# A graph-network kernel: the first of seven neighbour-sum passes by spread, scatter and linear read

## The diff under test

The field scatter and the gathers of pass 0 are replaced. Source, destination, type and weights are loaded straight into SBUF, and the ranking is the first work. The input stage leaves `support` in `acc` in SBUF, and `relu(layernorm(x))` goes to DRAM until it is read back during pass 0. Then each edge's row of `support[dst]` is made on TensorE: VectorE makes one-hot matrices by dst, TensorE transposes them, VectorE copies them to SBUF, TensorE multiplies them with the tile of `acc`, and VectorE adds the product to the edge's ring slot. ScalarE multiplies a finished row by its edge weight, and GpSimd scatters whole rows of 1056 bytes (256 features, dst, src, weight, padding) to DRAM in src order. The degree counts run inside the same loop. Pass 0 then reads that array linearly through SyncE's queue, eight chunks in one DMA; GpSimd copies index and weight out of the rows, and ScalarE makes the keys. In passes 1 and 6 ScalarE multiplies the gathered rows in the ring by the weight, and the one-hot matrices come from one compare for eight steps. COLS is 784 and ROW is 264. The core of the diff, cut:

```diff
...
-        by_srcD = dram("by_srcD", [TAB * P, FIELDS])
+        by_src = dram("by_src", [COLS * P, ROW])
...
+            def sorted_rows(i, ks):
+                for k in ks:
+                    if not (isinstance(i, int) and i < 1):
+                        sums_done = sp.value_load(free_row[1][:, ds(GROUP * LAP * (i - 1) + GROUP * (k + 1) - 1, 1)],
+                                                  min_val=1, max_val=2 * GROUPS)
+                        sp.wait_ge(half_sums, 2 * LAP + sums_done)
+                        sp.wait_ge(fields_out, 2 * (LAP * (i - 1) + k + 1))
+                    at = P * GROUP * (LAP * i + k)
+                    sp.dma_start(ring[:, GROUP * k:GROUP * (k + 1), :],
+                                 (by_src[at:at + P * GROUP] if isinstance(i, int) else by_src[ds(at, P * GROUP)]).rearrange(
+                                     "(j p) f -> p j f", p=P)).then_inc(sorted_in[k], 16)
+            sp.wait_ge(tile_in, 16 * 8)
+            for k in range(LAP):
+                sp.wait_ge(sorted_out[k], 16 * GROUP * groups_of[k])
+            sorted_rows(0, range(LAP))
+            with sp.Fori(1, CHUNK_GROUPS // LAP // 2) as i:
+                sorted_rows(i, range(LAP))
+            sp.wait_ge(psem("degrees"), 1)
+            for b in range(2):
+                sp.wait_ge(IN.store[b], 16 * TABLE_TILES[b])
+            sp.dma_start(keep[:, :, :], hD.rearrange("(t p) d -> p t d", p=P)).then_inc(h_in, 16)
+            with sp.Fori(CHUNK_GROUPS // LAP // 2, CHUNK_GROUPS // LAP) as i:
+                sorted_rows(i, range(LAP))
+            sorted_rows(CHUNK_GROUPS // LAP, range(CHUNK_GROUPS % LAP))
...
+            def support(t, i, b):
+                act.wait_ge(IN.t.sem, IN.t.at("prod", t))
+                nc.scalar.copy(acc[:, ds(t, 1), :], ps_M[:, b:b + 1, 0:D]).then_inc(IN.s.sem, 1)
...
+                def scale(i, k):
+                    act.wait_ge(gathered[k], 16 * GROUP * ((l - 1) * groups_of[k] + i + 1))
+                    for j in range(GROUP * k, GROUP * (k + 1)):
+                        ins = nc.scalar.activation(ring[:, j, 0:D], ring[:, j, 0:D], ACT.Copy,
+                                                   scale=weight[:, ds(GROUP * LAP * i + j, 1)])
+                    ins.then_inc(arrived, 1)
...
+            def clear_slots(i, k):
+                if not (isinstance(i, int) and i < 1):
+                    act.wait_ge(sorted_out[k], 16 * GROUP * i)
+                nc.scalar.copy(ring[:, GROUP * k:GROUP * (k + 1), 0:D], wide(zeros).to_broadcast([P, GROUP, D]))
+                nc.scalar.copy(ring[:, GROUP * k:GROUP * (k + 1), D:D + FIELDS],
+                               record[:, ds(GROUP * (LAP * i + k), GROUP), :]).then_inc(slots_ready, 1)
+
+            def finish_rows(i, k):
+                at = GROUP * (LAP * i + k)
+                halves = act.value_load(free_row[0][:, ds(at + GROUP - 1, 1)], min_val=1, max_val=2 * GROUPS)
+                act.wait_ge(row_added, HALF * halves)
+                for j in range(GROUP):
+                    slot = GROUP * k + j
+                    nc.scalar.activation(ring[:, slot, 0:D], ring[:, slot, 0:D], ACT.Copy,
+                                         scale=record_row[:, ds(FIELDS * (at + j) + 2, 1)])
+                nc.scalar.copy(stage[:, GROUP * k:GROUP * (k + 1)], rank_i[:, ds(at, GROUP)]).then_inc(rows_final, 1)
+
+            def finish_lap(i, ks):
+                for k in ks:
+                    finish_rows(i, k)
+                    if not (isinstance(i, int) and LAP * i + k + 3 >= CHUNK_GROUPS):
+                        clear_slots(i if k < 1 else i + 1, (k + 3) % LAP)
...
+            def src_keys(g):
+                need = act.value_load(need_row[1][:, ds(GROUP * g + GROUP - 1, 1)], min_val=1, max_val=CHUNK_GROUPS)
+                act.wait_ge(fields_out, 2 * need)
+                act.load(key_slots, slot_row[1][:, ds(GROUP * g, GROUP)])
+                act.load(key_tiles, tile_row[1][:, ds(GROUP * g, GROUP)])
+                for j in range(GROUP):
+                    slot = act.snap(key_slots[j], min_val=0, max_val=LAP * GROUP - 1)
+                    t = act.snap(key_tiles[j], min_val=0, max_val=TILES - 1)
+                    ins = nc.scalar.activation(S_key[:, ds(GROUP * g + j, 1)], ring_row[:, ds(ROW * slot + D + 1, 1)],
+                                               ACT.Identity, bias=neg_base[:, ds(t, 1)])
+                ins.then_inc(keys_ready, 1)
...
-            def body(i):
-                for h in range(2):
-                    if not isinstance(i, int):
-                        pool.wait_ge(sorted_out[h], 16 * (SORT_SLOTS // 2) * i)
-                    n, at = SORT_SLOTS // 2, SORT_SLOTS * i + SORT_SLOTS // 2 * h
-                    nc.gpsimd.tensor_copy(sort_stage[:, n * h:n * (h + 1)], rank_i[:, ds(at, n)]
-                                          ).then_inc(sort_staged, 1)
-                    nc.gpsimd.tensor_copy(rec_stage[:, n * h:n * (h + 1), :], record[:, ds(at, n), :]
-                                          ).then_inc(sort_staged, 1)
-                    pool.wait_ge(sort_staged, 4 * i + 2 * h + 2)
+                nc.gpsimd.indirect_dma_start(
+                    out=raw_step[:, i, :], out_offset=None, in_=dstD,
+                    in_offset=bass.IndirectOffsetOnAxis(ap=step_chunk[0][:, i:i + 1], axis=0)).then_inc(gath, 16)
+            pool.wait_ge(cells_turned, 6)
+            nc.gpsimd.memset(ring[:, :, D:ROW], 0.0).then_inc(ring_tail, 1)
+
+
+            def put_rows(i, ks):
+                for k in ks:
+                    pool.wait_ge(rows_final, LAP * i + k + 1)
                     pool.sem_inc(passed, 1)
-                    for j in range(h * SORT_SLOTS // 2, (h + 1) * SORT_SLOTS // 2):
+                    for j in range(GROUP):
+                        slot = GROUP * k + j
                         nc.gpsimd.indirect_dma_start(
-                            out=by_srcD, out_offset=bass.IndirectOffsetOnAxis(ap=sort_stage[:, j:j + 1], axis=0),
-                            in_=rec_stage[:, j, :], in_offset=None).then_inc(sorted_out[h], 16)
-            pool.wait_ge(psem("records"), 1)
-            body(0)
...
+                            out=by_src, out_offset=bass.IndirectOffsetOnAxis(ap=stage[:, slot:slot + 1], axis=0),
+                            in_=ring[:, slot, :], in_offset=None).then_inc(sorted_out[k], 16)
+            with pool.Fori(0, CHUNK_GROUPS // LAP) as i:
+                put_rows(i, range(LAP))
+            put_rows(CHUNK_GROUPS // LAP, range(CHUNK_GROUPS % LAP))
+
+
+            def copy_fields(i, ks):
+                for k in ks:
+                    pool.wait_ge(sorted_in[k], 16 * (i + 1))
+                    for to, f in ((S_idx, 0), (S_w, 2)):
+                        nc.gpsimd.tensor_copy(to[:, ds(GROUP * (LAP * i + k), GROUP)],
+                                              ring[:, GROUP * k:GROUP * (k + 1), D + f]).then_inc(fields_out, 1)
...
-            gathers(tables[0], 0, stored(IN))
...
+            def compare(to, index, n, values):
+                return nc.vector.tensor_tensor(
+                    to, index.rearrange("p (o e) -> p o e", o=1).to_broadcast([P, GROUP, n]),
+                    values.rearrange("p (j o) -> p j o", o=1).to_broadcast([P, GROUP, n]), ALU.is_equal)
+
+            def row_hot(g, k):
+                if not (isinstance(g, int) and g < 2):
+                    dve.wait_ge(hots_turned, 2 * (g - 1))
+                compare(onehot[:, GROUP * k:GROUP * (k + 1), :], iota_ps, P, D_key[:, ds(GROUP * g, GROUP)]
+                        ).then_inc(row_hots, 1)
+
+            def count(g):
+                if not (isinstance(g, int) and g < 1):
+                    dve.wait_ge(hist_used, g)
+                for v, (hi, lo) in enumerate(((src_hi, src_lo), (dst_hi, dst_lo))):
+                    compare(lo_hot[:, v], iota[:, :], P, lo[:, ds(GROUP * g, GROUP)])
+                    ins = compare(hi_hot[:, v], iota[:, 0:TILES], TILES, hi[:, ds(GROUP * g, GROUP)])
+                ins.then_inc(hist_hots, 1)
+
+            def expand(g, k):
+                starts = isinstance(g, int) and g < 1
+                if not (isinstance(g, int) and g == GROUPS - 1):
+                    row_hot(g + 1, 1 - k)
+                dve.load(slots_r, slot_row[0][:, ds(GROUP * g, GROUP)])
+                need = dve.value_load(need_row[0][:, ds(GROUP * g + GROUP - 1, 1)], min_val=1, max_val=CHUNK_GROUPS)
+                slots = [dve.snap(slot, min_val=0, max_val=LAP * GROUP - 1) for slot in slots_r]
+                for h in range(2):
+                    dve.wait_ge(hots_turned, 2 * g + h + 1)
+                    if not starts:
+                        dve.wait_ge(row_halves, 2 * (g - 1) + h + 1)
+                    nc.vector.tensor_copy(turned_hot[:, h, :], hot_T[h][:, :]).then_inc(turned_out, 1)
+                if not (isinstance(g, int) and g >= CHUNK_GROUPS):
+                    count(g)
```

(174 more changed lines are left out.)

477 lines of the change are left out of this document (204 added, 273 removed).

## The program it belongs to

```python
def _segment_sum(src, seg, n):
    return jax.ops.segment_sum(src, seg, n)
...
h = relu(layernorm(x))                                        # layer 0: two hops
support = h @ weight
h1 = segment_sum(edge_weight[:, None] * support[dst], src, n)    # pass 0
h2 = segment_sum(edge_weight[:, None] * h1[dst], src, n)         # pass 1
x = x + relu(hop_w[0] * h1 + hop_w[1] * h2 + h)
...
agg = segment_sum(h[src], dst, n) * inv_deg                   # layer 1: three times, passes 2 to 4
...
h = segment_sum((dinv[src] * dinv[dst])[:, None] * h[dst], src, n)   # layer 2: pass 5
...
msg = all_msg[rel_type, src] * norm * gate                    # layer 3: pass 6
agg = segment_sum(msg, dst, n)
```

## The kernel as it stood

| what | value |
|---|---|
| time, median of three | 9481.0 us (9479.83 to 9482.94) |
| the profiled execution's own time | 9479.66 us |
| its span in the profile | 9477.9 us |
| granted TensorE clock, mean | 0.77 |
| TensorE busy | 5358.2 us (57%) |
| VectorE busy | 4918.3 us (52%) |
| ScalarE busy | 830.5 us (9%) |
| GpSimd busy | 6153.7 us (65%) |

### One profiled run, no edit

One profiled execution on the slowest core, in us unless ns is written; L12 is line 12 of the kernel. 1 busy time (PEld: TensorE's weight loads), 2 busy tenths in 40 slices (PEclk: granted clock), 3 DMA queues, 4 the chain that ended last, 5 costly groups with the idle time before them and its releaser, 6 DMA issues. The chain is left out here.

```text
span 9477.9 us, 108965 instructions
## 1 busy us (share of the span) xinstructions
PE 5358.2 (57%) x18518; PEld 3863.4 (41%) x18519; DVE 4918.3 (52%) x11393; ACT 830.5 (9%) x2505; POOL 6153.7 (65%) x6608
## 2 busy tenths in 40 slices
PE   4341015665555555556555565554465579985565
PEld 3221014443444444444444444443344444444444
DVE  6951026666566654544455445546544443346666
ACT  0010000000000030001100020000100024430000
POOL 1877767776777747776677757776677720027776
PEclk9555557777777788878888888887677789997777
DMA  0010013333333343333333333333333333333333
GB/s 27 1 35 22 1 41 105 105 105 118 104 105 105 105 133 105 105 105 100 105 105 105 105 100 105 105 105 106 108 105 105 105 125 135 135 126 105 105 105 116
DMA packets 489175, 909.92 MB, mean 96 GB/s; under 512 B 133216, under 2 KB 312465, under 8 KB 489030
## 3 DMA queue, kind: packets, MB, share of 16 engines
q0 software_dynamic: 289408, 723.22, 26.7%
q1 hardware_dynamic: 188112, 177.76, 5.8%
q10 hardware_dynamic: 11574, 8.03, 0.3%
HBM read 752.80 MB, written 157.36 MB: 96 GB/s over the span
## 5 line engine op out<-in xcount | busy, mean ns | idle before, releaser
L1359 PE MATMUL ps_sum<-ring,onehot 128*128 x11648 | 3922.2, 509 | 3020.3 <-SPq L414 2541.2
L788 POOL DMA_INDIRECT ring<-table,stage x4704 | 4450.3, 946 | 1508.3 <-issue 1368.4
L1359 PEld LDWEIGHTS ps_sum<-ring,onehot 128*128 128x128 f32 x11648 | 2991.4, 264 | 3950.6 <-issue 3342.5
L1111 DVE TENSOR_TENSOR acc<-acc,ps_sum 128x256 f32 x4992 | 2098.6, 420 | 2717.0 <-PE ps_sum L1359 2118.5
L762 POOL DMA_INDIRECT by_srcD<-ring,acc x784 | 815.8, 1041 | 264.2 <-issue 241.7
L788 POOL DMA_INDIRECT ring<-rel_table,stage x784 | 741.4, 946 | 280.3 <-issue 268.4
L803 POOL COPY acc<-zeros 128x256 f32 (+1 forms) x245 | 103.7, 424 | 1012.0 <-ACT nh L683 707.5
L1305 PE MATMUL ps_sum<-ring,nhT 128*128 128x512 f32 x1568 | 712.0, 597 | 0.6 <-PEq L83 0.2
L1097 DVE TENSOR_SCALAR onehot<-ps_M,early 128x128 f32<-128x128 f32 x1664 | 549.0, 402 | 18.5 <-issue 17.2
L1111 DVE TENSOR_TENSOR keep<-keep,ps_sum 128x256 f32 x832 | 349.7, 420 | 367.4 <-PE ps_sum L1359 268.4
L1305 PE MATMUL ps_M<-W,nhT 128*128 128x256 f32 x1372 | 419.4, 433 | 105.3 <-DVE nt L1060 97.2
(11 more groups left out here) (169 smaller groups left out, 2510.3 us busy)
## 6 DMA issues: line engine op xcount, KB each, us to landing
rel_table<-onehot SPq DMA_DIRECT2D x392, 256.0 KB, 2.1
ring<-table,stage POOLq DMA_INDIRECT x4704
table<-nt SPq DMA_DIRECT2D x245, 128.0 KB, 1.7
by_srcD<-ring,acc POOLq DMA_INDIRECT x784, 2.3
ring<-rel_table,stage POOLq DMA_INDIRECT x784
nx<-in_x_dram SPq DMA_DIRECT2D x96, 128.0 KB, 2.1
table<-acc SPq DMA_DIRECT2D x1, 6272.0 KB, 19.9
x1D<-ny SPq DMA_DIRECT2D x49, 128.0 KB, 1.9
```

The source lines that it names most:

```text
L788: nc.gpsimd.indirect_dma_start(out=ring[:, slot, :], out_offset=None, in_=table, in_offset=bass.IndirectOffsetOnAxis(ap=stage[:, slot:slot ...
L1111: nc.vector.tensor_tensor(a, a, ps_sum[:, j:j + 1, :], ALU.add).then_inc(added, 1)
L1359: ins = nc.tensor.matmul(ps_sum[:, j:j + 1, :], onehot[:, GROUP * (k % 2) + j, :], ring[:, ds(slot, 1), :], start=True, stop=True)
```

## Expected

GpSimd was taken to bound where the change acts, with three engines nearly tied in the new row-making. 400 + 1150 + 25 + 655 = 2230 against 2330 us: 100 us won, so 9385 us, range 9240 to 9570.

## Timing with the edit

Run time went down by 1.6%.

| | before | after |
|---|---|---|
| time, median of four | 9480.4 us | 9327.4 us (9324.7 to 9329.6) |
| the profiled execution's own time | 9479.66 us | 9329.61 us |
| span in the profile | 9477.9 us | 9327.8 us |
| granted TensorE clock, mean | 0.77 | 0.811 |
| GpSimd busy | 6153.7 us | 5430.6 us |

The ratio is 0.9838, 95% interval 0.9821 to 0.9855: 153 us faster, against 95 forecast.

A forecast was written before the change was run, and what follows sets the result against it.

The forecast's parts named there:

- GpSimd's issue time: Gathers of pass 0 before: 946 ns busy plus 291 ns "issue" each, 1.237 us, so 784 make about 970 us.
- The spread: Making and scattering the rows, 104 groups: VectorE 11 us, TensorE some 10, scatters 10.9, nearly tied; 1150 us.
- preparation: Sort and input stage ahead of the row-making, no longer hidden: input stage 170 us, row-making starting near 400 us.
- the linear pass: Pass 0 read linearly: TensorE 5.4 us a group, VectorE 3.4 + 1.2 plus gaps; 6.3 with waits, 655 us.
- the step between spread and pass: Between the last row scatters and pass 0: 25 us to drain and start reading.
- its first pass: Pass 0 of the kernel before: gathers running from 1360 to 2330 us.
- a scatter of whole rows: GpSimd's scatters while rows are made: about 1.36 us each, 10.9 us a group of eight.
- The eight adds: VectorE's additions of products to ring slots, per group while rows are made: 3.4 us.
- such a ring: Row-making's transposes, copies, products, adds wait for each other: 13.5 us a group, 1400 us, time 9630; slower overall 0.24.
- TensorE's cost of a product: TensorE's products, taken from the kernel before: 16 x 0.337 = 5.4 us a group.
- The weighted passes: Two later passes: ScalarE's scaling hides behind GpSimd and adds only a few us each.

## Review

### Why the prediction came out right, and which terms were off

The prediction said 9385 us, 95 faster; measured were 9327 us, 153 faster. The events came in the forecast order and GpSimd's issue time was the right cause, but several terms and one reason were wrong, and the errors partly cancelled. The spread, in which each edge's row is made and scattered, took 79 us more than its term; preparation took 67 us less, the linear pass 44 less, the step between spread and pass 10 less, and the kernel before ended its first pass 16 us later than assumed. Together that is 58 us in favour of the change. The 79 us of the spread alone would have left a gain of 16 us; that the forecast stayed this near to the measurement is luck.

**The main cause.** The kernel is faster because the first of seven passes no longer pays GpSimd's issue time. As gathers the pass took 990 us, 1.24 us for each of 784 indirect DMAs; as linear reads of eight chunks each it takes 611 us, 379 less. With the same rows in the same order brought by indirect DMAs again, and nothing else changed but a small addition of indices on GpSimd (0.24 us a group), the kernel took 9873 us, 545 more, and was 4% slower than the kernel before. What comes ahead of the pass is a loss: its first rows can be read 221 us later than the first gather used to start (1577 against 1356 us), because sort, input stage and row scatter now follow each other. 379 - 221 = 158 us, of which 8 are given back later.

**The scatter was not removed, only widened.** The prediction let a scatter of whole rows cost what the field scatter cost, about 1.36 us each beside a busy VectorE. That held: 835 us busy and 225 us of "issue" for 784 are 1.35 us each, and undisturbed ones take 0.97 + 0.30 us for 1056 bytes a row, where those of 12 bytes took 0.96 + 0.30. So the change removes one GpSimd pass and not two.

**Preparation and input stage** were put at 400 us; the spread started at 333. The input stage took 131 us between its first and last statistics, where 170 were assumed. With the scatter beside it, it had taken 220; VectorE's waits for its input tiles fell from 130 to 45 us.

**The spread** was put at 1150 us, 11 us a group, with VectorE, TensorE and GpSimd nearly tied by their own work; it took 1229, 11.8 us a group. The reason given was wrong: by busy time none of the engines was full, VectorE with 921 us of those 1229, GpSimd with 823, TensorE with 753. Two orders of nearly the same length set the pace, and both held a wait that the sum had left out. One is VectorE's own: one-hot, 1.1 us on average in which it waits for its own register loads, copies, count compares, adds, 11.4 us in all. The eight adds also take 4.36 us from first to last, where 3.4 were counted. The other is a ring of waits: VectorE copies the transposed one-hots, TensorE multiplies for 5.4 to 6.6 us, VectorE adds the second half, makes the next one-hot, waits the same 1.1 us for its register loads, and copies again. Where the products took 5.4 us a group took 11.4, where they took 6.6 it took 12.4, and the two kinds took turns.

With all degree counts left out (3.6 us of VectorE's work a group) the time fell by only 20 to 26 us, since the ring stayed; with TensorE's count products alone left out it did not fall at all. With the register loads moved behind the copies, and every count kept, it fell by 140 us, to 9187 us. The prediction had named such a ring as the strongest way to the slower side, but at 13.5 us a group. It was right in kind, and shorter than feared, because the transposes and half of the adds lie beside it.

**The linear pass** was put at 655 us, 6.3 a group; from the first field copy to the end it took 605, 5.8 a group. By the trace of the kernel after VectorE's own sequence bounds it: one compare of 1.22 us and eight adds in 4.35 us follow each other in a group of 5.45 us, and in the 510 us from 1640 to 2150 its adds wait for products 2 us. No run took work out of this pass to confirm that. The prediction took TensorE's cost of a product from the kernel before, in whose sums TensorE waits for rows: 509 ns a matmul record, and in this very pass 526 at a granted clock of 0.76. In the linear pass the clock was 0.98 and a record lasted 398 ns.

**The weighted passes**, two later ones in which ScalarE now scales the gathered rows, were said to hide that behind GpSimd at a few us each. That held for the sum of all that comes after pass 0: 8 us lost in all.

### What to carry to other kernels

Where every indirect DMA costs its issuer some 1.25 us, as here for rows of 12, 1024 and 1056 bytes, count the indirect DMAs and not the bytes: permuting data once with a scatter that had to be done anyway turns a later gather into linear reads. When work that was hidden beside a long queue is put in series, add up the ring of waits through the engines beside each engine's own order, gaps included, and try the counterpart: a busy engine whose work can be taken away with little effect is not the only bound. Look then for what both orders share; here that was a gap of 1.1 us. Ahead of the one instruction that another engine waits for, no register loads should stand; behind it they were nearly free here.

### What the runs showed of the hardware

- Register loads have a place-dependent price. In VectorE's queue the load of eight numbers took 0.91 us and the load of one 0.53 (medians), and the two with their arithmetic left a gap of 1.17 us between a compare and the copy; behind the copies 0.27 us was left. A move of three lines was worth 140 us over 104 groups, some 88 of them the gap itself.
- A scatter took 0.97 us. Of the 224 that overlapped one of VectorE's count compares, whose two inputs both lie in SBUF, 170 took longer: most of them 1.3 us, some up to 1.99. Of the 560 others none took more than 0.99, also those beside the one-hot compare of the same size, whose column numbers come from PSUM; and with the counts left out the longest of all 784 took 1.02. The Trainium skill, "SBUF — State Buffer", section "SBUF: two separate sides", says that a VectorE operation with two SBUF inputs and a GpSimd operation that reads SBUF need a shared port pair, which the one that starts first holds for its whole instruction while the other waits. The trace agrees in which compares disturb the scatters; the scatters grew by 0.3 us in most cases and by 1.0 at most, where the longest compare lasts 1.22.
- TensorE's granted clock was 0.98 in the linear pass and 0.73 in the same pass with gathers, with the same 832 products: nearly always at 2.4 GHz in the one, a mix of 2.4 and 1.2 GHz in the other. In the first TensorE was busy 410 us in 580, in the second 575 in 1120. The Trainium skill, "TensorE: Matmul & The Clock Gate", section "What's actually happening", says that the throttled state is the default and that activity lifts it; these two runs agree in the direction: TensorE's waits for VectorE's adds lasted 0.9 us on average in the first and 4.9 in the second.
